# Groups of 496 edges on 124 partitions instead of 512 on 128, in a two-layer graph kernel

**Profile.** How to read it: one execution, slowest core, us unless ns; L and a number is a source line. 1 busy time by engine, 2 the same in 40 slices (tenths; PEclk the granted TensorE clock), 3 DMA queues, 4 the chain that set the end, 5 groups by cost and what they waited for, 6 DMA issues and landing times.

```text
span 4164.6 us, 105693 instructions
## 1 busy us (share of the span) xinstructions
PE 3761.3 (90%) x30382; PEld 3256.1 (78%) x30382; DVE 2326.0 (56%) x5943; ACT 1510.8 (36%) x4210; POOL 3074.4 (74%) x3246
## 2 busy tenths in 40 slices
PE   7988888888888888888799999999999999999998
PEld 6777777777777777777678888888888888888887
DVE  6555555555555555555645555555555555555576
ACT  4333333333333333333443333333333333333354
POOL 7777777777777777777457777777777777777775
PEclk9999999999999999999889999999999999999998
DMA  3111111111111111111134444444444444444443
GB/s 95 40 39 39 40 39 40 39 39 40 39 40 39 40 39 39 40 39 40 38 112 118 119 118 118 117 118 118 119 119 118 117 118 118 119 118 118 115 125 96
DMA packets 208849, 331.25 MB, mean 80 GB/s; under 512 B 73021, under 2 KB 156664, under 8 KB 208792
## 3 DMA queue, kind: packets, MB, share of 16 engines
q0 software_dynamic: 129040, 238.05, 23.1%
q1 hardware_dynamic: 79752, 92.49, 7.6%
HBM read 323.09 MB, written 7.22 MB: 79 GB/s over the span
## 4 chain that ended last, share of the span: by engine, by line
POOL 41%; issue 34%; PE 10%; DMA 9%; DVE 4%; POOLq 1%; ACT 0%; DVEq 0%; SPq 0%; ACTq 0%
POOL kvg L471 41%; DMA kvg<-kv_table,idx 7%; PE bank L1358 2%; PE bank L1377 1%; PE bank L1367 1%; DVE prod L1015 1%; PE bank L1394 1%; DVE msg L1039 1%; DMA kvg<-in_x_dram,idx 1%; PE bank L1197 1%; PE bank L1351 1%; PE bank L1208 1%; PE bank L1257 0%; DVE S L745 0%; PE bank L1240 0%
## 5 line engine op out<-in xcount | busy, mean ns | idle before, releaser
L471 POOL DMA_INDIRECT kvg<-kv_table,idx x1613 | 1525.2, 946 | 517.2 <-issue 467.4
L471 POOL DMA_INDIRECT kvg<-in_x_dram,idx x1613 | 1527.0, 947 | 492.4 <-issue 487.5
L762 DVE TENSOR_TENSOR_SCAN scan<-keepC,scan,bank 96x512 f32<-96x512 bf16 x404 | 515.3, 1276 | 489.4 <-PE bank L1208 489.4
L1197 PE MATMUL bank<-ident,kvg 128*96 128x128 f32 x3232 | 450.2, 283 | 222.1 <-DMA kvg<-in_x_dram,idx 212.2
L1197 PEld LDWEIGHTS bank<-ident,kvg 128*96 128x96 f32 x3232 | 365.5, 163 | 286.0 <-DMA kvg<-in_x_dram,idx 212.6
L1358 PE MATMUL bank<-ident,S 128*64 128x128 f32 x3232 | 438.4, 280 | 124.9 <-DVE S L745 122.6
L1004 DVE TENSOR_TENSOR prod<-kvg,bank 128x384 f32<-128x384 f32 x404 | 223.1, 552 | 526.6 <-DMA kvg<-kv_table,idx 394.3
L1358 PEld LDWEIGHTS bank<-ident,S 128*64 128x64 f32 x3232 | 349.1, 138 | 213.3 <-issue 213.3
L1257 PEld LDWEIGHTS bank<-S,scanE 128*96 128x96 f32 x3232 | 339.7, 166 | 217.2 <-issue 214.7
L551 ACT COPY scanE<-bank 128x384 f32<-128x384 f32 x404 | 193.1, 478 | 751.6 <-PE bank L1249 751.6
L1377 PE MATMUL bank<-qwin,scan 64*128 64x96 f32 x3232 | 461.4, 284 | 0.0
(11 more groups left out here) (163 smaller groups left out, 5117.9 us busy)
## 6 DMA issues: line engine op xcount, KB each, us to landing
ea<-in_edge_attr_dram SPq DMA_DIRECT2D x402, 192.0 KB
kvg<-in_x_dram,idx POOLq DMA_INDIRECT x1613, 2.5
kvg<-kv_table,idx POOLq DMA_INDIRECT x1613
kv_table<-stage SPq DMA_DIRECT2D x6, 672.0 KB, 3.3
xN<-in_x_dram SPq DMA_DIRECT2D x6, 336.0 KB, 3.3
out_dram<-stage SPq DMA_DIRECT2D x5, 384.0 KB
src_all<-in_src_groups_dram SPq DMA_DIRECT2D x1, 804.0 KB
stage<-in_dst_groups_dram SPq DMA_DIRECT2D x1, 804.0 KB
```

What stands on the lines that cost most here:

```text
L471: pool.indirect_dma_start(out=to[:, r, j, :], out_offset=None, in_=table, in_offset=bass.IndirectOffsetOnAxis(ap=idx[:, r, j:j + 1], axis= ...
L762: dve.tensor_tensor_scan(out=scan[:, r % 2, :], data0=keepC[:, r % 2, :], data1=bank[2 + r % 2][0:D, :], initial=scan[:, (r + 1) % 2, GE - ...
L1197: pe.matmul(bank[0][0:D, j:GE:J], xg[:, r, j, 0:D], ident[:, :], start=True, stop=True)
```

**Timings so far.**

| | before |
|---|---|
| measured time, median | 4165.46 us (4160.03 to 4170.89) |
| profiled execution, span | 4164.6 us |
| PE busy | 3761.3 us (90%) |
| POOL busy | 3074.4 us (74%) |
| DVE busy | 2326.0 us (56%) |
| ACT busy | 1510.8 us (36%) |
| gathers in pass 1, pass 2 | 1613, 1613 |
| their POOL busy time | 1527.0 us, 1525.2 us |

**Reference program.**

```
q, k, v = x1 @ Wq + bq, x1 @ Wk + bk, x1 @ Wv + bv;   e = edge_attr @ We + be
score   = k[src] * q[dst] * e, summed per head (8 heads of 12), clipped, then exp
out     = (sum over edges of score * v[src]) / (sum of score), plus x1, row norm
```

**Patch.**

`P` becomes 124 for everything laid out by edges, and a new `PN = 128` takes its place for everything laid out by nodes. So `GE = 496`, `FULL = 415` whole groups and a tail of 410 edges (before: 402 and a tail of 426), `TURNS = 104` turns of 4 groups (before: 101). Before, one gather of the empty last group stood beside 4 for each of 403 groups; now there are 4 for each of 416. The strips of nodes that pass 1 finishes per turn go from 62 to 60 nodes, and `T0`, the turn where the work on output tiles begins in pass 2, from 89 to 92.

```diff
-P = 128
+PN = 128
+P = 124
 J = 4
 GE = P * J
...
-NT = -(-N // P)
+NT = -(-N // PN)
...
-SW = N // TURNS + 1
+SW = 60
...
-T0 = 89
+T0 = 92
...
-        ea = sb("ea", [P, R, J, D])
+        ea_all = sb("ea", [PN, R, J, D])
+        ea = ea_all[0:P, :, :, :]
...
-                    act.copy(xeC[0:D, r % 2, :], bank[0][0:D, :])
-                    act.copy(keepC[:, r % 2, :], bank[1][0:D, :]).then_inc(s_xec, 1)
+                    act.copy(xeC[0:D, r % 2, :], bank[0][0:D, 0:GE])
+                    act.copy(keepC[:, r % 2, :], bank[1][0:D, 0:GE]).then_inc(s_xec, 1)
...
-                        pe.matmul(bank[0][0:D, j:GE:J], xg[:, r, j, 0:D], ident[:, :], start=True, stop=True)
+                        pe.matmul(bank[0][0:D, j:GE:J], xg[:, r, j, 0:D], ident[0:P, 0:P], start=True, stop=True)
...
-                    pe.matmul(bank[2 + b][0:D, :], w_pool[:, :], xeC[:, b, :], start=True,
+                    pe.matmul(bank[2 + b][0:D, 0:GE], w_pool[:, :], xeC[:, b, :], start=True,
                               stop=True).then_inc(s_hpT, 1)
```

More of the change, by code:

```diff
@@ L29 @@
 W = 64
-NT = -(-N // P)
-NFULL = N // P
-NTAIL = N - NFULL * P
-NP = NT * P
+NT = -(-N // PN)
+NFULL = N // PN
+NTAIL = N - NFULL * PN
+NP = NT * PN
 K7 = 7
-KC = K7 * P
+KC = K7 * PN
 NK = NT // K7
@@ L58 @@
 AHEAD = 4
+EDGES_IN = 48 if TAIL >= J else 32
 def build(nc, x, src, dst, src_m, src_t, dst_m, dst_t, prv_m, prv_t, nxt_m, nxt_t, edge_attr, Ws1, Wn1, Wp, bp, Ws2, Wn2,
@@ L71, in build @@
         kv_table = nc.dram_tensor("kv_table", (NP, 2 * D), F32, kind="Internal").ap()
-        xN = sb("xN", [P, NT, D])
-        stage = sb("stage", [P, NT, 2 * D])
+        xN = sb("xN", [PN, NT, D])
+        stage = sb("stage", [PN, NT, 2 * D])
         xT = sb("xT", [DSUM, NP])
-        acc = sb("acc", [P, 2, NP])
+        acc = sb("acc", [PN, 2, NP])
         flat = stage[:, :, :].rearrange("p t c -> p (t c)")
-        spare, nxt, dsts, prv, tmpE = (flat[:, n * NG * J:(n + 1) * NG * J] for n in range(5))
+        spare, nxt, dsts, prv, tmpE = (flat[0:P, n * NG * J:(n + 1) * NG * J] for n in range(5))
         nxt_i, dst_i, prv_i = nxt.bitcast(I32), dsts.bitcast(I32), prv.bitcast(I32)
@@ L85, in build @@
         rel = sb("rel", [P, NG, 2, J])
-        keep = sb("keep", [P, NG, J], BF16)
+        keep_all = sb("keep", [PN, NG, J], BF16)
+        keep = keep_all[0:P, :, :]
         base_i = sb("base_i", [1, NG], I32)
@@ L102, in build @@
         stC = scan[0:W, :, :]
-        prod = sb("prod", [P, 2, J * D])
+        prod_all = sb("prod", [PN, 2, J * D])
+        prod = prod_all[0:P, :, :]
         sc = sb("sc", [P, 2, J * H])
         msg = sb("msg", [P, 2, J, DMSG])
[L107 to L110, removed]
+        ident = sb("ident", [PN, PN])
+        identb = sb("identb", [PN, PN], BF16)
+        first_row = sb("first_row", [PN, PN])
+        iotaW = sb("iotaW", [PN, W])
         w_self1 = sb("w_self1", [D, D])
@@ L119, in build @@
         gb = sb("gb", [D, 4])
-        eps_col = sb("eps_col", [P, 2])
-        ones_col = sb("ones_col", [P, 1])
+        eps_col = sb("eps_col", [PN, 2])
+        ones_col = sb("ones_col", [PN, 1])
         warm = sb("warm", [1, 1])
@@ L131, in build @@
         shs = sb("shs", [D, 1])
-        small = keep[:, :, :].rearrange("p g j -> p (g j)").bitcast(F32)
+        small = keep_all[:, :, :].rearrange("p g j -> p (g j)").bitcast(F32)
         lnst = small[:, 0:K7 * 6].rearrange("p (k c) -> p k c", k=K7)
@@ L138, in build @@
         nz = small[:, 320:320 + K7 * H].rearrange("p (k h) -> p k h", k=K7)
-        hn = prod[:, :, :].rearrange("p b c -> p (b c)")[:, 0:K7 * D].rearrange("p (k c) -> p k c", k=K7)
+        hn = prod_all[:, :, :].rearrange("p b c -> p (b c)")[:, 0:K7 * D].rearrange("p (k c) -> p k c", k=K7)
         share_rest = prod[0:D, 1, 0:REST]
@@ L160, in build @@
         same_head = kvg[0:D, 0, :, :].rearrange("p j c -> p (j c)")[:, 0:DMSG]
[L162 to L167, removed]
+        bank = [ctx.enter_context(nc.psum_tensor(f"bank{k}", [PN, 512], F32)) for k in range(8)]
+        iota1 = bank[7][0:P, 512 - W:512]
+        iota2 = [bank[2 + b][0:P, J * D:J * D + W] for b in range(2)]
+        weight_p = [bank[6 + b][0:P, 512 - J * H:512].rearrange("p (j h) -> p j h", j=J) for b in range(2)]
         s_x = [sem(f"s_x_part{k}") for k in range(NK)]
@@ L310, in edges @@
                 n = tail.shape[0]
-                sp.dma_start(to[:, 0:FULL * J], main).then_inc(done, 16)
-                sp.dma_start(to[0:n // J, FULL * J:(FULL + 1) * J],
-                             tail[0:n // J * J].rearrange("(p j) -> p j", j=J)).then_inc(done, 16)
+                sp.dma_start(to[0:P, 0:FULL * J], main).then_inc(done, 16)
+                if n >= J:
+                    sp.dma_start(to[0:n // J, FULL * J:(FULL + 1) * J],
+                                 tail[0:n // J * J].rearrange("(p j) -> p j", j=J)).then_inc(done, 16)
                 sp.dma_start(to[n // J:n // J + 1, FULL * J:FULL * J + n % J],
@@ L333, in _ @@
                 sp.dma_start(xN[:, i * K7:i * K7 + tiles, :],
-                             x[i * KC:i * KC + tiles * P, :].rearrange("(t p) c -> p t c", p=P)).then_inc(s_x[i], 16)
+                             x[i * KC:i * KC + tiles * PN, :].rearrange("(t p) c -> p t c", p=PN)).then_inc(s_x[i], 16)
                 if i == 2:
@@ L337, in _ @@
                         sp.dma_start(w[:, :], v[:, :]).then_inc(s_w, 16)
-            sp.dma_start(xN[0:NTAIL, NFULL, :], x[NFULL * P:N, :]).then_inc(s_x[NK - 1], 16)
+            sp.dma_start(xN[0:NTAIL, NFULL, :], x[NFULL * PN:N, :]).then_inc(s_x[NK - 1], 16)
             for w, v, b in ((w_kv[:, 0:D], Wk, bk), (w_kv[:, D:2 * D], Wv, bv),
@@ L382, in store_rows @@
                 sp.wait_ge(s_yfin, t1)
-                sp.dma_start(out[t0 * P:t1 * P, :].rearrange("(t p) c -> p t c", p=P), y[:, t0:t1, :]
+                sp.dma_start(out[t0 * PN:t1 * PN, :].rearrange("(t p) c -> p t c", p=PN), y[:, t0:t1, :]
                              ).then_inc(s_yout, 16)
@@ L403, in tail_load @@
                     e0, whole = FULL * GE, TAIL // J
[L404 to L407, removed]
+                    if whole:
+                        sp.dma_start(ea[0:whole, r, :, :].rearrange("p j c -> p (j c)"),
+                                     edge_attr[e0:e0 + whole * J, :].rearrange("(p j) c -> p (j c)", j=J)
+                                     ).then_inc(s_tail, 16)
+                        sp.wait_ge(s_tail, 16)
                     sp.dma_start(ea[whole:whole + 1, r, 0:TAIL % J, :].rearrange("p j c -> p (j c)"),
@@ L423, in _ @@
             sp.wait_ge(s_yfin, NT)
-            sp.dma_start(out[NFULL * P:N, :], y[0:NTAIL, NFULL, :]).then_inc(s_yout, 16)
+            sp.dma_start(out[NFULL * PN:N, :], y[0:NTAIL, NFULL, :]).then_inc(s_yout, 16)
             sp.wait_ge(s_yout, 16 * (QUADS // 2 + 3))
@@ L430, in _ @@
                     load_ends(c, s_ends2)
-                    sp.dma_start(ea[0:EC, 0, 0, :], edge_attr[bass.ds(c * EC, EC), :]).then_inc(s_ends2, 16)
+                    sp.dma_start(ea_all[0:EC, 0, 0, :], edge_attr[bass.ds(c * EC, EC), :]).then_inc(s_ends2, 16)
                 def store(i, tiles):
                     sp.wait_ge(s_fin, i * K7 + K7)
-                    sp.dma_start(out[bass.ds(i * KC, tiles * P), :].rearrange("(t p) c -> p t c", p=P),
+                    sp.dma_start(out[bass.ds(i * KC, tiles * PN), :].rearrange("(t p) c -> p t c", p=PN),
                                  xN[:, bass.ds(i * K7, tiles), :]).then_inc(s_out, 16)
@@ L440, in _ @@
                 store(NK - 1, K7 - 1)
-                sp.dma_start(out[NFULL * P:N, :], xN[0:NTAIL, NFULL, :]).then_inc(s_out, 16)
+                sp.dma_start(out[NFULL * PN:N, :], xN[0:NTAIL, NFULL, :]).then_inc(s_out, 16)
                 sp.wait_ge(s_out, 16 * (NK + 1))
@@ L454, in _ @@
             pool.affine_select(out=ident[:, :], in_=ident[:, :], compare_op=ALU.not_equal, fill=1.0, base=0,
-                               pattern=[[-1, P]], channel_multiplier=1).then_inc(s_iden, 1)
+                               pattern=[[-1, PN]], channel_multiplier=1).then_inc(s_iden, 1)
             pool.affine_select(out=first_row[:, :], in_=first_row[:, :], compare_op=ALU.is_equal, fill=0.0, base=0,
-                               pattern=[[0, P]], channel_multiplier=1).then_inc(s_iden, 1)
+                               pattern=[[0, PN]], channel_multiplier=1).then_inc(s_iden, 1)
             pool.wait_ge(s_iden, 6)
@@ L533, in _ @@
             act.copy(warm[:, :], ones_col[0:1, :])
-            act.wait_ge(s_src, 48)
-            act.copy(acc[:, 1, :], eps_col[:, 1:2].to_broadcast([P, NP])).then_inc(s_free0, 1)
+            act.wait_ge(s_src, EDGES_IN)
+            act.copy(acc[:, 1, :], eps_col[:, 1:2].to_broadcast([PN, NP])).then_inc(s_free0, 1)
             act.copy(xT[D:DSUM, :], ones_col[D:DSUM, :].to_broadcast([1, NP]))
@@ L551, in back_copy @@
                     act.copy(scanE[:, r % 2, :, :],
```

(53 more changed lines are left out.)

20 lines of the change are left out of this document (10 added, 10 removed).

**After the run.** The edit cost 31.1% of the run time.

The changed kernel takes 5457.65 us (two runs, 5456.7 to 5458.6) against 4165.46 us: ratio 1.311, interval 1.306 to 1.317. It is 31% slower, 1292 us.

The account below looks back on a forecast made before the run. GpSimd's gathers were taken to bound both edge passes: 128 us for added gathers less 25 us for fewer rows made 103 us more than before, 4268 us, with a range of 4060 to 4390 us.

Parts of the forecast that it names:

- That the gathers set both passes: Both edge passes: GpSimd starts a gather every 1.248 and 1.254 us, each keeping it busy 0.944 to 0.946 us.
- More gathers, 51 a pass at 2.50 us for the two, 128 us: Both edge passes: 1,664 gathers each instead of 1,613; at unchanged cost per gather, 128 us more, to 4293 us.
- That a gather of 124 rows costs GpSimd what one of 128 costs, less up to 3%: GpSimd's gathers: at most 0.030 us less each, 98 us in all; a quarter of busy time by rows assumed, 25 us.
- That 124 rows might spread worse over the DMA engines and slow the loop to 4380 us: Second pass, little slack behind gathers: each might land 0.5 us later, making the time some 4380 us; no separate chance given.
- The way to a faster kernel, that an uneven count makes the gather cheaper: GpSimd's gathers cheaper by more than their rows, TensorE next; halfway there some 4040 us; no separate chance given.
- That shorter shapes elsewhere count for nothing: Outside the gathers: shorter matmuls, copies and scans save time only on engines that wait, so 0 us.

**Why the prediction was wrong.**

The main cause is one term: an indirect gather of 124 rows keeps GpSimd busy 1291 ns, one of 128 rows 946 ns. There are 3,328 gathers, they set the pace of both edge passes, and 3328 x 0.345 us = 1148 us of the 1292 us. With the gather alone cut to 124 rows in the kernel before, the time went from 4169.34 to 5282.54 us; with the gather alone put back to 128 rows in the changed kernel, it went from 5457.65 to 4393.05 us.

- **That the gathers set both passes: right.** GpSimd starts them 0.3 us apart, before and after, and waits for nothing outside itself in over nine of ten cases.
- **More gathers, 51 a pass at 2.50 us for the two, 128 us: right.** They are part of the 5311 us that 2 x 1,664 gathers take against 4036 us for 2 x 1,613.
- **That a gather of 124 rows costs GpSimd what one of 128 costs, less up to 3%: wrong, and this is the step that failed.** The forecast took off 25 us for the rows saved; the trace shows 345 ns more for each gather, 1148 us in all. The profile before had only gathers of 128 rows, so nothing in it bore on the count, and a smooth law through one point was taken for granted. The runs showed that the cost goes by count / k, with k the largest divisor of the count up to 16: 128 is 16 x 8, and 124 is 4 x 31. The packets of a gather read as k equal parts of data and 16 - k parts of as many 4-byte fillers. That GpSimd's time is the writing of all these elements fits the 13 ns that each step of count / k adds, but no run took it apart from a cost of the longest part alone. With sixteen counts in one run, 120 rows took 1.00 us, 124 rows 1.29, 122 rows 1.67 and 127 rows 2.55, and 32 rows 0.87. The Trainium skill states the divisor rule in "DMA: Bandwidth & Descriptors", section "Why a DMA increments its semaphore by 16 and not by 1"; the packets of a gather agree with it, with 4 sets of 31 rows at 124 and 15 of 8 rows at 120.
- **That 124 rows might spread worse over the DMA engines and slow the loop to 4380 us: right in its premise, and far too small.** The spread was worse, but the price fell on GpSimd's own busy time. It was expected in the landing, at 0.5 us each; the median from issue to landing in pass 1 went from 2.5 to 3.3 us, and the gathers mostly hid it.
- **The way to a faster kernel, that an uneven count makes the gather cheaper: wrong in sign.** Of sixteen counts, those not divisible by 16 all took longer than 128 rows did.
- **That shorter shapes elsewhere count for nothing: right for this kernel in the passes,** where GpSimd covers all. With the gather put back to 128 rows the rest of the change costs 96 us more than the 128 us of added gathers (4393.05 - 4169.34 = 224 us). About 24 us are a later start: the four edge lists of 804 KB land late on 124 partitions, and in the changed kernel the first selection matrix is made 27 us later. About 85 us are in pass 2, where TensorE was granted 0.89 of its clock, was busy 98% of the time, and became the bound; at full clock it took 4.52 us a group, less than the 5.00 us of four gathers. (Both are worked out from one profiled execution of 4395.6 us, and sum to a little more than 96.) In the changed kernel itself only the later start shows, some 22 us beside the 1275 us of the gathers: it made 106 gathers up to 200 us where (200 - 4.1) / 1.594 = 123 fit, 27 us lost, against 5 us before.

The granted clock, 0.80 in the mean of the changed kernel, is no cause of its time. It fell to 0.827 too where only the gathers were slower and every TensorE shape was that of before, and there the time rose by 1113 us, where 3,226 gathers at 346 ns more give 1116. What is open: why TensorE's clock was granted at 0.89 in pass 2 with 128-row gathers and 124-row tiles, while it was 1.00 with 128-row tiles and the same gathers. TensorE hardly waited there, and not for the edge load. Whether the tiles, the later start or the changed edge load brought it about, no run took apart.

**What to carry to other kernels.**

Choose the row count of an indirect gather by its largest divisor up to 16, not by its size. Where gathers bound a kernel, a multiple of 16 rows is cheapest, and four rows fewer can cost 36% more (1291 against 946 ns). Take the largest multiple that fits, as 32 rows still took 0.87 us and 128 rows 0.95. If a tile must be 124 rows high, gather 128 and read 124: that brought 5457.65 back to 4393.05 us, still 5% over the kernel with 128-row tiles. When a profile holds a cost at one size only, its cost at another size is unknown, and the range of a forecast has to say so. An engine that looks 90% busy at a reduced clock need not be the bound: TensorE was not at 93% and 0.76 with gathers of 124 rows, and was at 98% and 0.89 with gathers of 128. Look at who waits for whom first.

**What the runs showed of the hardware.**

- A gather's time on GpSimd is 0.95 us for 128 rows, 8 for each of 16 DMA engines, some 0.04 us more for any k below 16, and 13 ns more for each further element an engine (from 1.00 us with 8 to 2.55 us with 127). It isn't sensitive to the row's bytes: 384 and 768 B rows took 1290 and 1292 ns.
- With k below 16 a gather has packets that read as fillers for the other engines, as many elements as the data parts have, of 4 bytes each: 36 packets of 44 and 36 B for one gather of 124 rows in pass 1, none at 128 rows.
- Plain loads to 124 partitions are slower as well: the wait for the second 804 KB list was 19.0 us and had been 0.5 us, while 120 partitions made it 3.6 us. A load of 124 rows had 4 packets of 4 B beside its rows, one of 128 rows 16.
